# Eight-core attention and gated-MLP kernel: more rotation buffers in the opening, row loads issued by ScalarE, an earlier and a split weight conversion

**Trace summary.** How to read it: one execution, slowest core, us unless ns; L and a number is a source line. 1 busy time by engine, 2 the same in 40 slices (tenths; PEclk the granted TensorE clock), 3 DMA queues, 4 the chain that set the end, 5 groups by cost and what they waited for, 6 DMA issues and landing times.

```text
span 1480.5 us, 27084 instructions; the slowest of 8 cores (1457.0 to 1480.5 us)
## 1 busy us (share of the span) xinstructions
PE 1405.9 (95%) x7426; PEld 619.9 (42%) x7426; DVE 937.2 (63%) x1584; ACT 779.2 (53%) x2441; POOL 790.5 (53%) x1311
## 2 busy tenths in 40 slices
PE   4888989998799999999999999999999999999998
PEld 2444434343344434443444444444444444444443
DVE  4676857675575567776766666666666566666321
ACT  4232457665465565554555655566665566566310
POOL 3665856564566555566556654444466644444421
PEclk9999999999999999999999999999999999999999
DMA  9877499999997999999998934443899554432733
GB/s 237 188 184 157 96 161 136 142 127 108 219 249 196 242 209 171 178 164 205 192 281 231 254 99 113 101 112 90 196 242 220 139 121 100 90 102 60 193 117 132
DMA packets 302022, 242.57 MB, mean 164 GB/s; under 512 B 210097, under 2 KB 262322, under 8 KB 301874
## 3 DMA queue, kind: packets, MB, share of 16 engines
q1 hardware_dynamic: 257040, 194.95, 57.0%
q0 software_dynamic: 42944, 43.26, 22.7%
q10 hardware_dynamic: 1890, 2.63, 0.7%
HBM read 203.76 MB, written 45.68 MB: 168 GB/s over the span
## 4 chain that ended last, share of the span: by engine, by line
PE 68%; DMA 12%; SPq 5%; DVE 4%; issue 4%; ACT 3%; POOL 2%; DVEq 0%; POOLq 0%; ACTq 0%
PE ps L797 31%; PE ps L814 20%; DMA dT<-d_sb 8%; PE ps L828 7%; PE ps L719 4%; PE ps L761 4%; SPq L532 3%; DMA scr_q<-eo 2%; PE ps L780 2%; ACT p_sb L1057 2%; SPq L482 2%; DVE negm L917 1%; POOL eo L626 1%; ACT th L1045 1%; DMA xrow<-x_attn 1%
## 5 line engine op out<-in xcount | busy, mean ns | idle before, releaser
L797 PE MATMUL ps<-xn_fm,wgu 128*128 128x512 bf16 x3072 | 689.1, 381 | 12.7 <-DMA wgu<-wgu_i 5.1
L1057 ACT ACTIVATE p_sb<-ps,negm 128x256 bf16<-128x256 f32 x1024 | 473.7, 474 | 371.3 <-DVE negm L917 368.7
L635 POOL TENSOR_SCALAR p_sb<-p_sb,rz 128x256 bf16<-128x256 bf16 x512 | 252.9, 494 | 491.1 <-DVE rz L922 490.6
L797 PEld LDWEIGHTS ps<-xn_fm,wgu 128*128 128x128 bf16 x3072 | 292.9, 98 | 386.1 <-issue 53.4
L917 DVE TENSOR_REDUCE negm<-ps 128x4 f32<-128x1024 f32 x256 | 311.7, 1218 | 91.3 <-PE ps L761 91.1
L814 PE MATMUL ps<-h_sb,wd_sb 128*128 128x512 bf16 x1536 | 346.4, 380 | 0.0
L637 POOL TENSOR_SCALAR p_sb<-p_sb,rz,lamt 128x256 bf16<-128x256 bf16 x512 | 289.1, 565 | 0.0
L1045 ACT ACTIVATE th<-ps,zbias 128x512 f32<-128x512 f32 x256 | 176.0, 688 | 200.3 <-PE ps L814 108.6
L935 DVE SCALAR_TENSOR_TENSOR hu<-th,ps 128x512 bf16<-128x512 f32 x192 | 131.6, 685 | 152.5 <-ACT th L1045 150.4
L814 PEld LDWEIGHTS ps<-h_sb,wd_sb 128*128 128x128 bf16 x1536 | 147.8, 98 | 184.8 <-issue 12.3
L1057 ACT ACTIVATION_READ_ACCUMULATOR p_sb<-ps,negm 128x1 f32 x1024 | 209.3, 204 | 0.0
(11 more groups left out here) (63 smaller groups left out, 647.7 us busy)
## 6 DMA issues: line engine op xcount, KB each, us to landing
wd_sb<-scr_wd SPq DMA_DIRECT2D x46, 768.0 KB, 6.2
wgu<-wgu_i POOLq DMA_DIRECT2D x48, 512.0 KB, 10.6
wgu<-scr_gu SPq DMA_DIRECT2D x48, 512.0 KB, 3.9
xrow<-x_ffn SPq DMA_DIRECT2D x32, 512.0 KB, 5.4
xt<-x_res SPq DMA_DIRECT2D x64, 256.0 KB, 4.4
out<-xt SPq DMA_DIRECT2D x64, 256.0 KB, 3.5
scr_gu<-wgu SPq DMA_DIRECT2D x24, 512.0 KB, 7.9
scr_q<-eo SPq DMA_DIRECT2D x36, 256.0 KB, 5.0
```

Source lines behind the costliest of these rows:

```text
L635: e.tensor_scalar(p_sb[r][:, h, 0, :], p_sb[r][:, h, 0, :], rz[:, r, 2 * h:2 * h + 1], CY, ALU.mult, ALU.mult)
L797: ins = e.matmul(ring_bank(RB[b][0]), wgu[x][:, 8 * up + k, :], xn_fm[:, k, 512 * half:512 * half + 512], start=(k == 0), stop=(k == 7))
L1057: ins = e.activation(p_sb[u % 4][:, h, p, :], score_ps(u)[:, h, p, :], AF.Exp, bias=negm[:, u % 4, i:i + 1], scale=1.0, accum_out=zs[:, u ...
```

**Starting point.**

- time, median of 3: 1473.89 us
- profiled execution, its own time: 1482.1 us
- its span, slowest core (core 6): 1480.5 us
- spans of the other seven cores: 1457.0 to 1472.9 us
- TensorE busy: 1405.9 us (95%)
- VectorE, ScalarE, GpSimd busy: 937.2, 779.2, 790.5 us
- first transpose on TensorE: 12.31 us
- first projection on TensorE: 23.25 us
- transposed probabilities, median time to landing, 165 to 400 us: 17.5 us
- output weights, one DMA, time to landing: 22.1 us

**Computes.**

```python
x = L0_attn_x                                   # (2, 16384, 1024) float32
xn = layernorm(x)
# attention: 16 heads, 2 kv groups, d = 64, windows of 256 keys, step 128
q1, q2 = xn @ Wq1, xn @ Wq2                     # (2, 16, L, 64)
k1, k2, v = xn @ Wk1, xn @ Wk2, xn @ Wv         # (2, 2, L, 64)
q1, k1 = rope(q1, k1);  q2, k2 = rope(q2, k2)   # even/odd pairs, sin/cos of the position
a1 = softmax(win(q1) @ win(k1).T / 8) @ win(v)
a2 = softmax(win(q2) @ win(k2).T / 8) @ win(v)
a = concat_windows(a1 - lam * a2)[:, :L]        # lam = clip(exp(lq1.lk1) - exp(lq2.lk2) + 0.8, 0.1, 0.9)
s = a @ Wout + bout
# gated MLP with int32 weights scaled by 1/127, hidden 3072
h = silu(xn @ wg.T) * (xn @ wu.T)
g = silu(h @ wd.T)
return x + s * g
```

**Change tried.** The `eo` tiles go from three to six in the opening (27 rotations, `EOX`), and the pairs `r_e`, `r_o` from two to three (`RX`). Later rotations use three and two as before. The new tiles lie over `a_sb`, so the first eviction of attention values waits for the last opening stores of `eo` 4 and 5. The row loads of the opening from tile 4 on are issued by ScalarE instead of SyncE, and the short rope table is asked for ahead of `normalise(4)`. The transposes and evictions of tiles 9 to 20 come one beat later. The eight conversions of the down matrix start at beats 45, 57, ... instead of 73, 85, ...; the output weights are cast by four DMAs of 1 MB read at beats 70, 82, 94 and 106 instead of one at beat 69.

```diff
@@ -126,16 +126,24 @@
     return (j, 512, 128) if kind == "S" else (j, TB(blk), 512)
 
 
+NOPEN = ROTS_THROUGH[0]
+EOX = [i % 6 if i < NOPEN else (i - NOPEN) % 3 for i in range(NROT)]
+
+
 def _store_counts():
 
-    tot, out = [0, 0, 0], []
+    tot, held, out, prev = [0] * 6, {}, [], []
     for i in range(NROT):
-        tot[i % 3] += 16
+        prev.append(held.get(EOX[i]))
+        held[EOX[i]] = i
+        tot[EOX[i]] += 16
         out.append(list(tot))
-    return out
-
-
-EO_TOT = _store_counts()
+    return out, prev
+
+
+EO_TOT, EO_PREV = _store_counts()
+RX = [i % 3 if i < NOPEN else (i - NOPEN) % 2 for i in range(NROT)]
+R_PREV = [max([k for k in range(i) if RX[k] == RX[i]], default=None) for i in range(NROT)]
 K_ROT = [max(ROT_OF[b] for b in ROT_B if BEATS[b][1] == k and BEATS[b][2] == 8) for k in range(4)]
 K_AT = {ROT_B[K_ROT[k]] + 7: k for k in range(4)}
 P_GROUPS = (0, 1)
@@ -166,7 +174,7 @@
         _b = STAT_INIT[_s]
         if _s >= 9:
             LOAD_AT[LOAD_INIT[_s]] = _s
-        STAT_AT[_b], NORM_AT[_b + 1], TR_AT[_b + 3 + (_s >= 9)] = _s, _s, _s
+        STAT_AT[_b], NORM_AT[_b + 1], TR_AT[_b + 3 + 2 * (_s >= 9)] = _s, _s, _s
     else:
         _b = ROW_AT[_s]
         LOAD_AT[_b - 2], STAT_AT[_b + 3], NORM_AT[_b + 4], TR_AT[_b + 6] = _s, _s, _s, _s
@@ -229,7 +237,8 @@
         (CAST_AT if WT[_t][2] else FETCH_AT).setdefault(WT[_t - 4][7] + (2 if WT[_t][2] else 1), []).append(_t)
     if WT[_t][4]:
         KEEP_AT.setdefault(WT[_t][6] + 1, []).append(_t)
-CONV_AT = {GS[0] + 6 + 12 * m: m for m in range(8)}
+CONV_AT = {45 + 12 * m: m for m in range(8)}
+WO_AT = {GS[0] + 3 + 12 * q: q for q in range(4)}
 
 
 def _down_loads():
@@ -351,7 +360,10 @@
         tab_sb = sb("tab_sb", [128, 3, 512], F32, over=o_z + 8192)
         r_e = [sb(f"r_e{i}", [128, 2, 512], BF16, over=o_z + 14336 + 2048 * i) for i in range(2)]
         r_o = [sb(f"r_o{i}", [128, 2, 512], BF16, over=o_z + 18432 + 2048 * i) for i in range(2)]
-        eo = [sb(f"eo{i}", [128, 2, 512], BF16, over=o_z + 22528 + 2048 * i) for i in range(3)]
+        eo = [sb(f"eo{i}", [128, 2, 512], BF16, over=o_z + 22528 + 2048 * i) for i in range(4)]
+        r_e.append(sb("r_e2", [128, 2, 512], BF16, over=o_a + 7680))
+        r_o.append(sb("r_o2", [128, 2, 512], BF16, over=o_a + 9728))
+        eo += [sb(f"eo{i}", [128, 2, 512], BF16, over=o_a + 11776 + 2048 * (i - 4)) for i in (4, 5)]
         o_wo = at[0]
         wo_sb = sb("wo_sb", [128, 8, 8, 128], BF16)
         xna2 = sb("xna2", [128, 8, 512], BF16, over=o_wo)
@@ -410,7 +422,7 @@
         s_t1 = mksem("s_t1")
         s_t2 = mksem("s_t2")
         s_rq = mksem("s_rq")
-        s_eo = [mksem(f"s_eo{i}") for i in range(3)]
+        s_eo = [mksem(f"s_eo{i}") for i in range(6)]
         s_cv = [mksem(f"s_cv{i}") for i in range(8)]
         s_xt = [mksem(f"s_xt{i}") for i in range(2)]
         s_q = [mksem(f"s_q{i}") for i in range(3)]
@@ -435,8 +447,7 @@
         s_ae = mksem("s_ae")
 
         unit = lambda u: (u // 16, (u // 8) % 2, u % 8)
-        last_p = [POS["P", g + 2, JLAST, 1] for g in P_GROUPS]
-        last_init = POS["P", 1, JLAST, 1]
+        last_p = [POS["V", 2, 0, 0], POS["P", 3, JLAST, 1]]
         stored = lambda o_end, s: 16 * len(range(s, o_end, 3))
 
         with nc.Block("all") as blk:
@@ -457,11 +468,11 @@
                 def store_heads(i):
                     j, tb, tn = _rot_span(i)
                     e.wait_ge(s_rq, i + 1)
-                    e.dma_start(out=scr_q[j, :, :, tb:tb + tn], in_=eo[i % 3][:, :, 0:tn]).then_inc(s_eo[i % 3], 16)
+                    e.dma_start(out=scr_q[j, :, :, tb:tb + tn], in_=eo[EOX[i]][:, :, 0:tn]).then_inc(s_eo[EOX[i]], 16)
 
                 def load_k(b):
                     t0, n = (0, 640) if b == 0 else (TB(b), 512)
-                    for s in range(3):
+                    for s in range(6):
                         e.wait_ge(s_eo[s], EO_TOT[K_ROT[b]][s])
                     for h in range(2):
                         for o in range(2):
@@ -547,13 +558,11 @@
                     e.wait_ge(s_ox, o + 1)
                     e.dma_start(out=out[pz, m], in_=xt[o % 3][:]).then_inc(s_so[o % 3], 16)
 
-                for s in range(9):
-                    if s == 4:
-                        e.wait_ge(s_no, 1)
+                for s in range(4):
                     load_rows(s)
                 wd_next = 0
                 for b in range(NB + 20):
-                    if b in LOAD_AT:
+                    if b in LOAD_AT and LOAD_AT[b] >= NI:
                         load_rows(LOAD_AT[b])
                     if b - 3 in ROT_OF:
                         store_heads(ROT_OF[b - 3])
@@ -607,6 +616,14 @@
                                 in_=wd_i[m].rearrange("p (a k) -> p a k", a=6),
                                 max_dma_last_dim=2048).then_inc(s_cv[m], 16)
 
+                def convert_out(q):
+                    if q == 0:
+                        e.wait_ge(s_ff, FFN_OF(POS["V", 2, 0, 0]) + 1)
+                        e.wait_ge(s_dr, FFN_OF(POS["P", 2, JLAST, 1]) + 1)
+                    e.dma_start(out=wo_sb[:, 2 * q:2 * q + 2].rearrange("p a b c -> p a (b c)"),
+                                in_=wout[:, 2048 * q:2048 * q + 2048].rearrange("p (a k) -> p a k", a=2),
+                                max_dma_last_dim=2048).then_inc(s_wo, 16)
+
                 def inverse_deviation(s):
                     e.wait_ge(s_ve, s + 1)
                     e.tensor_tensor(rstd[:, s:s + 1], veps[:, s % 2:s % 2 + 1], nhalf[:],
@@ -618,12 +635,12 @@
                 def rotate(i):
                     j, tb, tn = _rot_span(i)
                     e.wait_ge(s_dr, FFN_OF(ROT_B[i]) + 1)
-                    if i >= 3:
-                        e.wait_ge(s_eo[i % 3], EO_TOT[i - 3][i % 3])
+                    if EO_PREV[i] is not None:
+                        e.wait_ge(s_eo[EOX[i]], EO_TOT[EO_PREV[i]][EOX[i]])
                     if ROTS_THROUGH[0] <= i < ROTS_THROUGH[0] + 3:
                         for s in range(3):
                             e.wait_ge(s_so[s], stored(16, s))
-                    e.tensor_tensor(eo[i % 3][:, :, 0:tn], r_e[i % 2][:, :, 0:tn], r_o[i % 2][:, :, 0:tn],
+                    e.tensor_tensor(eo[EOX[i]][:, :, 0:tn], r_e[RX[i]][:, :, 0:tn], r_o[RX[i]][:, :, 0:tn],
                                     ALU.add).then_inc(s_rq, 1)
 
                 def scale_rows(u):
@@ -657,12 +674,8 @@
                         e.dma_start(out=wv_sb[:].rearrange("p a b -> p (a b)"), in_=wv).then_inc(s_wv, 16)
                     if b in (42, 46, 50, 54):
                         cast_weights((42, 46, 50, 54).index(b))
-                    if b == GS[0] + 2:
-                        e.wait_ge(s_ff, FFN_OF(POS["V", 2, 0, 0]) + 1)
-                        e.wait_ge(s_dr, FFN_OF(POS["P", 2, JLAST, 1]) + 1)
-                        e.dma_start(out=wo_sb[:].rearrange("p a b c -> p a (b c)"),
-                                    in_=wout.rearrange("p (a k) -> p a k", a=8),
-                                    max_dma_last_dim=2048).then_inc(s_wo, 16)
+                    if b in WO_AT:
+                        convert_out(WO_AT[b])
                     if b in CONV_AT:
                         convert_down(CONV_AT[b])
                     for t in CAST_AT.get(b, []):
@@ -821,7 +834,7 @@
                     hh = 2 * g + half
                     take_bank(RB[b][0])
                     if O_OF[b] == 0:
-                        e.wait_ge(s_wo, 16)
+                        e.wait_ge(s_wo, 64)
                     if O_OF[b] % 8 == 0:
                         e.wait_ge(s_ae, 8 * (hh + 1))
                     for c in range(8):
@@ -886,22 +899,22 @@
                     if o == 0:
                         if j == JORD[0]:
                             e.wait_ge((s_tab, s_t1, s_t2, s_tab)[blk_], 32 if blk_ == 3 else 16)
-                        if i >= 2:
-                            e.wait_ge(s_rq, i - 1)
+                        if R_PREV[i] is not None:
+                            e.wait_ge(s_rq, R_PREV[i] + 1)
                     src = ring_bank(RB[b][0]).unsqueeze(1).to_broadcast([128, 2, 512])
                     angles = (tab_sb, tab_1, tab_2, tab_sb)[blk_][:, 1 - o:3 - o, :]
-                    turn((r_o if o else r_e)[i % 2][:], src, angles, j).then_inc(s_dr, 1)
+                    turn((r_o if o else r_e)[RX[i]][:], src, angles, j).then_inc(s_dr, 1)
 
                 def rope_short(b):
                     j, i = BEATS[b][2], ROT_OF[b]
                     e.wait_ge(s_ff, FFN_OF(b) + 1)
                     if j == JORD[0]:
                         e.wait_ge(s_ts, 16)
-                    if i >= 2:
-                        e.wait_ge(s_rq, i - 1)
+                    if R_PREV[i] is not None:
+                        e.wait_ge(s_rq, R_PREV[i] + 1)
                     for o in range(2):
                         src = ring_bank(RB[b][0])[:, 128 * o:128 * o + 128].unsqueeze(1).to_broadcast([128, 2, 128])
```

(21 more changed lines are left out.)

**Estimate beforehand.** TensorE was taken to bound the kernel, busy 1405.9 of 1480.5 us. Terms -12.5 - 8 + 4 = -16.5, less about 1.5 of that gain, gave 1473.9 - 15 = 1459 us; range 1443 to 1475.

**Effect.** The edit saved 1.0% of the run time.

The changed kernel takes 1459.1 us (median of four executions) against 1473.2 us. The ratio is 0.9895, with a 95% interval of 0.9853 to 0.9936. In microseconds that is 15.5, with an interval of 9 to 22.

What follows compares the result with a forecast made beforehand.

Steps and rivals of the forecast that it cites:

- Opening, forecast 12.5 us less without the conversions: Up to the first gate beat: hole removed (-5.5), half of 11.8 us (-6), clock about 1 us; together -12.5 us.
- the hole of 5.5 us: One TensorE wait in the opening, behind the three-buffer rotation; six eo buffers and a third rope pair remove it, -5.5 us.
- the 11.8 us: Opening transposes' wait for normalised rows, without some 14 us before the first projection; half taken as saved, -6 us.
- 1 us for the clock: Opening, granted clock 0.95: fewer holes on TensorE give back about 1 us.
- this chain: Opening: rotation waits 11.3 us for stores, VectorE 13.0 us for the rotation, TensorE pays one hole of 5.5 us.
- Early conversions in the opening, forecast +4 us: Two conversions of 2.25 MB traffic each fall among the opening's head stores and q and k loads: +4 us, an estimate.
- Behind the opening, forecast 8 us less: After the opening: split output weights and earlier conversions save the 4.1 us and a third of the 12.8 us, -8 us.
- The named waits: TensorE behind the opening: 12.8 us in three waits for transposed probabilities, 4.1 us for a weight tile.
- 1.5 us off: Whole kernel: about 1.5 us less gain, because the slowest core may not be the one that gains.

**Why the time came out as predicted, and which steps did not.**

Start times below are medians of the eight cores in one execution each. The opening ends with the first gate beat; the gate stretch runs from there to the first down beat, and the first down stage from there to the second group's first gate beat.

**The main cause.** The kernel is 1% faster because the rotation of projected heads in the opening has more buffers. With six instead of three `eo` tiles and three instead of two rope pairs, and nothing else changed, the first gate beat came at 149.7 us instead of 170.0 us, and one execution took 1459.1 us, where eleven of the kernel before in that session took 1470.9 to 1492.4 us. With the other parts of the opening as well (row loads issued by ScalarE, the table asked for earlier, transposes one beat later) it came at 148.2 us. This 1.5 us is not clear of noise, and the row loads and the table were not run alone. The later transposes alone gave nothing: 170.8 us.

**Opening, forecast 12.5 us less without the conversions: right in kind, too small.** Run alone, the opening's part moved the first gate beat by 21.8 us. The prediction took the hole of 5.5 us as gone, which it is in that run, but only 6 of the 11.8 us that the transposes waited, and 1 us for the clock. On the slowest core of before, the gaps of TensorE between 41 us and the first gate beat add to 15.5 us: 5.5 for the hole, 9.05 for transposes (3.24 + 1.42 + 2.44 + 1.02 + 0.93), 0.95 in two small ones. With the buffers all of them go but 0.47 us. The rest of the 11.8 us is one wait of 2.7 us, which ends at 39.7 us and stays (2.6 us with the buffers alone). The clock was the other mis-sized term. Three groups of matmuls right behind gaps of 3.2, 2.4 and 5.5 us took 8.76, 7.03 and 3.55 us where the same groups without a gap take 7.07, 5.34 and 1.90 us: 5.0 us in all, not 1. The granted clock up to 165 us was 0.95 before and is 0.99 with the buffers alone; over the three slow groups it was 0.81, 0.76 and 0.54, a mixture of its full 2.4 and its half of 1.2 GHz. By the Trainium skill, "TensorE: Matmul & The Clock Gate", section "What's actually happening", a gate sets the array's clock by how busy it has lately been; the slow groups behind gaps agree. Gaps and slow groups make 20.1 us, and the buffers gave 20.3.

**Why rows were late when VectorE was only 0.66 busy there (108.25 of 165 us).** VectorE computes the statistics of a row tile between rope multiplications, in program order. When a multiplication waits for a free rope pair, the statistics behind it wait too, then normalisation, then the transpose on TensorE. The waits "TensorE for normalised rows" were thus the same cause as the hole, one step further back. With the buffers alone both are gone on every core, but for 1.5 to 2.7 us from 30 us on. The prediction had this chain, and took it too small. It read 13.0 us of VectorE's waits for the rotation, but the same view of before has a second line with 17.2 us in nine short waits; the sum is 30.2 us on that core, 24 to 32 us on the eight cores, and 0.3 to 1.3 us with the buffers alone. The short waits come from having two rope pairs, the long ones from a store that holds the rotation up. With only the `eo` tiles added the short ones stay (first gate beat at 159.1 us), with only the third pair the long ones (161.1 us).

**Early conversions in the opening, forecast +4 us: right in kind, measured +6.4 us.** With the opening's part alone the first gate beat is at 148.2 us; with the conversions added it is at 154.6 us. On top of the old buffers they cost 8.9 us (178.9 against 170.0). The trace of after shows the path. On its slowest core GpSimd waits 11.7 us for one store of a head, then VectorE 7.7 us for the rotation, then TensorE 5.2 us; on seven of the eight cores TensorE has this wait, for 2.9 to 7.2 us. The timeline of GpSimd, core 4 of after:

```profile
146.78 4.20 POOL L643 TENSOR_TENSOR eo<-r_e,r_o 128x1024 bf16<-128x1024 bf16 x2 [11.67 <-DMA scr_q<-eo]
```

Ahead of that store SyncE issues twelve q loads. SyncE's timeline (start, and time from the first to the last issue of a row) of the slowest core, first with the old conversions (the opening's part of the change alone), then after:

```profile
112.88 1.91 SPq L492 DMA_DIRECT2D q_sb<-scr_q  x4
114.89 0.52 SPq L470 DMA_DIRECT2D scr_q<-eo  x1
115.76 10.30 SPq L492 DMA_DIRECT2D q_sb<-scr_q  x8
126.16 15.37 SPq L470 DMA_DIRECT2D scr_q<-eo  x8
```

```profile
113.14 5.49 SPq L493 DMA_DIRECT2D q_sb<-scr_q  x4
118.74 2.75 SPq L471 DMA_DIRECT2D scr_q<-eo  x1
121.84 15.54 SPq L493 DMA_DIRECT2D q_sb<-scr_q  x8
137.49 12.00 SPq L471 DMA_DIRECT2D scr_q<-eo  x7
```

The same issues take from 112.9 to 126.1 us, 13 us, without the early conversions, and from 113.1 to 137.4 us, 24 us, with them. On the eight cores it is 12 to 16 us without and 22 to 27 us with them. The head stores issued behind them start 11 us later. By the Trainium skill, "DMA: Bandwidth & Descriptors", section "Issuing engines are not separate DMA queues", transfers started by SyncE, ScalarE and GpSimd run on the same 16 DMA engines and interleave. This case agrees: with only the conversions, issued by GpSimd, brought forward, the rotation waited 22.6 us for SyncE's stores, and 11.3 us before (slowest cores).

**Behind the opening, forecast 8 us less: missed in the gate stretch, right for one wait in the down stage.** The named waits (4.1 us for a weight tile, 12.8 us for transposed probabilities in three waits) did nearly vanish. But the gate stretch is 205.6 us after and 204.1 us before. TensorE now waits there for VectorE instead, 9.0 and 6.9 us on the slowest core, right behind two waits of VectorE, 13.6 and 10.4 us, for the transposes to free its `d_sb` buffers. The kernel before has such waits too, 29.0 us in seven on its slowest core against 25.5 us in three, but none over 8.2 us. The DMA engines are as crowded there as before (share 1.16 after, 1.19 before), and the wait moved from one consumer to another. What the conversions do bring lies one stage later: the down stage of the first group takes 127.0 us instead of 134.3. The longest of the three waits that the prediction named, 8.5 us, lies there: it ends at 407.6 us, and the first down beat of that core starts at 384.7 us. In the old schedule the last conversion is issued at 374 us, shortly before the down beats; in the new one at 308 us. The views of the conversions' instructions give, before and then after:

```profile
L606 POOL DMA_DIRECT2D scr_wd<-wd_i x8: 730/746/766, 186.0 to 374.2; - x8
```

```profile
L615 POOL DMA_DIRECT2D scr_wd<-wd_i x8: 727/752/803, 109.5 to 308.0; - x8
```

On every core of before TensorE waits once for transposed probabilities between 370 and 520 us, for 2.2 to 8.5 us; here core 6, before:

```profile
PE ps L780 <- DMA dT<-d_sb: 8.5, 1, 8.5
```

No core of after shows such a wait between 360 and 500 us. With only the conversions and the split of the output weights, on the old opening, the down stage also takes 127.0 us, and every kernel with the old conversions has 134 to 137. Whether the earlier start or the split of the output weights does this was not separated.

**The net of the conversions.** They cost 6.4 us in the opening and bring 9.4 us in the first down stage (136.4 to 127.0). In measured time that is nothing that can be told from zero: to the kernel before, the opening's part alone has the ratio 0.988 (0.980 to 0.996), the whole change 0.9895 (0.985 to 0.994), the conversions alone 1.004 (0.999 to 1.008).

**The sum.** Forecast 1459 us, measured 1459.1 us. That exact hit is partly luck: the executions behind the ratio took 1451.1, 1456.2 and 1462.0 us, and the terms missed both ways. By the median core of the profiled executions the gain is 22 us, not 16.5 us: 15.4 in the opening (forecast 8.5 with the conversions' cost), 1.5 lost in the gate stretch and 7.3 won in the first down stage (forecast 8 won behind the opening), and 1.9 behind them (forecast none). Medians of stages do not add exactly. The prediction took 1.5 us off because the slowest core might not be the one that gains. No run shows this term: in the profiled executions the slowest core went from 1480.5 to 1454.7 us, which is more than the median core gained.

How much of the difference between 22 us and the measured 15.5 us is the spread of executions stays open (the interval reaches to 22). The executions point to the kernel before: its three behind the ratio took 1470.9 to 1473.9 us, while eleven in another session took 1470.9 to 1492.4 us, median 1479.0 us. Against that median the changed kernel, median 1456.2 us, would be 23 us faster; it was not run in that session, so this is a hint only. The gate stretch adds to the spread: after, it is 217.0 us on the slowest core, where the others have 197 to 212 us, and 198 to 218 us before.

**What to carry to other kernels.**

When an in-order engine serves both a ring of buffers and the work that feeds another engine, a full ring shows up as late input elsewhere: add the waits of both, and the slow matmuls behind each gap, when pricing a deeper ring. Read all lines of the wait for the ring, here 17.2 and 13.0 us, and not one. Count each ring on the way from producer to store by itself; here two rings, one short of a pair and one short of tiles, brought the next stage forward by 9 and 11 us, and by 20 us together. Moving DMA traffic out of a crowded stretch has its price where it lands: here it gave 9.4 us in one stage and took 6.4 us in another. So look at which stores with few buffers will share the engines there.

**What was not expected of the hardware.**

The early conversions, which GpSimd issues, stretched SyncE's issue of twelve q loads from 13 to 24 us (slowest cores, the change without the early conversions and with them). So load on the DMA engines showed not only as longer landing (the slowest of these loads took 9.2 us without and 15.0 us with them) but as an issuing queue that was held, with an unrelated store behind it. Behind a gap of 2.4 us on TensorE, a group of 24 matmuls took 7.03 us instead of 5.34, at a granted clock of 0.76 (1.2 GHz for a part of it) instead of 1.00.
